# Token stage: third taps of two image rows stacked into pairs of half-width products

## The chip, the core and the metric

One core of one Trainium2 chip runs the whole kernel. The metric is the device time of one execution in microseconds (us): the median of several runs, and for the profile the time of the one execution that was profiled. TensorE (in the rows PE; its weight loads PEld) does the matrix products, ScalarE (ACT) the sigmoids, square roots and casts, VectorE (DVE) products with data, reciprocals and copies out of PSUM, GpSimd (POOL) sums, and SyncE (SP) issues nearly all DMAs.

## What is computed

The program is a vision block: a gated 3x3 convolution makes tokens, then comes attention, then a feed-forward block with token choice. The change touches only the tokens:

```python
t = _unfold3x3(x)          # [B, HW, C*9], B = 8, C = 64, H = W = 56, zero padding of 1
h1 = jax.nn.relu(jnp.einsum('bld,dc->blc', t, W1) + b1)
s = jax.nn.sigmoid(jnp.einsum('blc,cd->bld', h1, W2) + b2)
out = jnp.einsum('bld,dc->blc', t * s, W3) + b3
```

So each of the nine taps has a hidden product (64 channels to 64), a gate (64 to 64, then a sigmoid), a product of the gate with the tap's pixels, and an output product (64 to 64); hidden and output products are summed over the taps. Behind the tokens stand, in the same stage of the kernel, a layer norm over 64 channels, the q, k and v products and the rotary embedding.

## The kernel before

All is float32 in this stage. Two images form a pair (PAIRS = 4); with 64 channels each they fill 128 partitions. A tile is 8 image rows of a pair, 448 pixels (CT); seven tiles make a pair (CTILES), 28 tiles the stage (NT). A tile number is n, and n % 7 its place in the pair.

The pixels lie in SBUF in two forms. `x_both` has image 0 of the pair on partitions 0 to 63 and image 1 on 64 to 127. `x_taps[:, e]` has image e twice: on partitions 0 to 63 as it is, on 64 to 127 shifted by one pixel. So taps 0 and 1 of a kernel row, stacked to 128 channels, are one operand. `load_rows` issues five loads for each tile, one tile's rows of the next pair each time.

The nine taps are worked through in six units u (UNITS_T). For u = 0, 1, 2, taps 0 and 1 of kernel row u are stacked: two products, one for each image, with 64 output columns (hidden, L459; token, L505) or 64 rows of weights (gate, L481); each of the two uses half of TensorE's array. For u = 3, 4, 5 there is tap 2 of kernel row u - 3 for both images at once: one 128x128 product with block-diagonal weights (`w1b`, `w2b`, `w3b`; L464, L484, L509). Either way a tile has nine gates of 128x448, in the order s = 0 to 8 given by

```python
def gate_ops(u):
    return [2 * u, 2 * u + 1] if u < KS else [KS + u]
```

Each gate s goes through one chain: gate product to `gate_ps` (two buffers), sigmoid on ScalarE (L568) to `gate` (a ring of four), product with the tap on VectorE (L622) to `gated` (a ring of four), token product into `token_ps`, summed over the taps. A float32 product shows as two matmul instructions in the rows.

The order on every engine is written out by hand, tile by tile and slot by slot (slot u of UNITS_T). On TensorE, slot u of tile n issues the gate products of unit u; one or two units of the hidden products of tile n + 1; the token products of unit u - 1 (in slot 0, those of the last unit of tile n - 1); and parts of the norm and projection of earlier tiles, as `posts(n, u)` lists them: in slot 0 the k product of tile n - 2 (`product_stage` stage 3), in slot 1 the centring product with `centre_sb` of tile n - 1 (L288), in slot 2 the mean of its squares with `mean_sb` (L294), in slot 5 its q product (L305). After the last token product of a tile TensorE waits, in its own queue, for `gated_used`, and then raises `token_ready`. The value products (L314) come in slot 0 of three tiles of a pair. In the tile with n % 7 = 4 the centring and the mean come one slot later, and the 128 text tokens of the pair go through the same stages.

ScalarE runs in the same slots: the sigmoids, the square of the centred values (slot 1), the square root of the variance (L331, slot 2) with the casts of tile n - 2 to bfloat16 behind it, more casts in slot 4, and the relu of tile n + 1 (L560) ahead of the last sigmoid. Sigmoid and square root need different tables, which are loaded twice in a tile. VectorE takes the tokens of tile n - 1 out of `token_ps` (`take_up_tile`, L604) in slot 0, gates, turns k in slot 0 and q in slot 5 (L358), and after the gatings of slot 3 takes the reciprocal of the standard deviation (L345) and multiplies (L347).

SP issues for each tile the store of `h0`, the five row loads, the twelve stores of the q and k terms, and the value stores, in this order.

Of the kernel before, what the change touches and what calls it, by code (L numbers as in the profile page):

```python
# [50 lines left out]
UNITS_T = 2 * KS  # L51
# [22 lines left out]
def tokens(nc, x, txt, conv_w, conv_b, proj_w, tables, h0_out, q_terms, k_terms, v_blocks):  # L74
# [5 lines left out]
    with ExitStack() as ctx:  # L80
# [11 lines left out]
        x_taps = sbuf("x_taps", [P, 2, PH, PW])  # L92
        txt_in = sbuf("txt_in", [TXT, P])
        w1p_sb = sbuf("w1p_sb", [P, KS, C])
        w1b_sb = sbuf("w1b_sb", [P, KS, P])
        w2p_sb = sbuf("w2p_sb", [P, KS, P])
        w2b_sb = sbuf("w2b_sb", [P, KS, P])
        w3p_sb = sbuf("w3p_sb", [P, KS, C])
        w3b_sb = sbuf("w3b_sb", [P, KS, P])
# [4 lines left out]
        b2_sb = sbuf("b2_sb", [P, UNITS_T])  # L104
# [36 lines left out]
        piece_loaded = [sem(f"rows{n}_loaded") for n in range(CTILES)]  # L141
        values_set = sem("value_ones_set")
# [84 lines left out]
        for n in range(NT):  # L227
            for u in range(UNITS_T):
                if u == 0:
                    slots += [("v",) + v for v in values_at(n)]  # L230
                    values += values_at(n)
                slots += [(("q", "k")[stage - 2], m, turned) for m, stage in posts(n, u) if stage >= 2
                          for turned in range(2)]
# [6 lines left out]
        def gate_ops(u):  # L240
            return [2 * u, 2 * u + 1] if u < KS else [KS + u]

        def load_rows(eng, p, n):

            r0, r1 = n * IMG_ROWS, (n + 1) * IMG_ROWS if n < CTILES - 1 else PH
            a, b = r0 * PW, r1 * PW
            eng.dma_start(x_both[:].rearrange("p h w -> p (h w)")[:, a:b], x[p][:, a:b]).then_inc(piece_loaded[n], 16)
            for e in range(2):
                flat = x_taps[:, e].rearrange("p h w -> p (h w)")
                for half in range(2):  # L250
                    eng.dma_start(flat[C * half:C * (half + 1), a:b],
                                  x[p][C * e:C * (e + 1), a + half:b + half]).then_inc(piece_loaded[n], 16)

# [154 lines left out]
        with nc.Block(no_gpsimd_drain=True) as block:  # L408
            @block.sync
            def _(sp):  # L410
                load_rows(sp, 0, 0)
                load_rows(sp, 0, 1)
                for n in range(2, CTILES):
                    load_rows(sp, 0, n)
                load_text(sp, 0)
                for n in range(1, NT + 1):
                    pair, i = (n - 1) // CTILES, (n - 1) % CTILES
                    store_h0(sp, taken_before(n - 1), pair, i * CT, CT)
                    if pair + 1 < PAIRS:

                        sp.wait_ge(hidden_ready, n)
                        sp.wait_ge(gated_ready, SHIFTS * n)
                        load_rows(sp, pair + 1, i)
                    if n % CTILES == TEXT_AT:
                        text = POST[text_post(n)]
                        store_h0(sp, text[3], *text[0:3])
                        if pair + 1 < PAIRS:
                            load_text(sp, pair + 1)
                    if n >= 2:
                        store_parts(sp, POST_OF[n - 2])  # L430
                        if (n - 1) % CTILES == TEXT_AT:
# [12 lines left out]

            @block.tensor
            def _(pe):
                def hidden(n, u):
                    i = n % CTILES
                    r0 = i * IMG_ROWS
                    if u == 0:  # L450
                        if n == 0:
                            pe.wait_ge(w1_loaded, 16 * 3)
                        else:
                            pe.wait_ge(h1_ready, n)
                        for piece in range(i, min(i + 2, CTILES)):
                            pe.wait_ge(piece_loaded[piece], 16 * ROW_LOADS * (n // CTILES + 1))
                    if u < KS:
                        for e in range(2):
                            last = nc.tensor.matmul(hidden_ps[C * e:C * (e + 1), 0:CT], w1p_sb[:, u],  # L459
                                                    x_taps[:, e, r0 + u:r0 + u + IMG_ROWS, 0:W],  # L460
                                                    start=(u == 0), stop=False, skip_group_check=True)
                    else:
                        row = r0 + u - KS
                        last = nc.tensor.matmul(hidden_ps[:, 0:CT], w1b_sb[:, u - KS],  # L464
                                                x_both[:, row:row + IMG_ROWS, 2:2 + W],
                                                start=False, stop=(u == UNITS_T - 1), skip_group_check=True)
                    if u == UNITS_T - 1:
                        last.then_inc(hidden_ready, 1)

                def gates(n, u):  # L470
# [4 lines left out]
                    for s in gate_ops(u):  # L475
# [3 lines left out]
                        if u < KS:  # L479
                            e = s % 2  # L480
                            nc.tensor.matmul(gate_ps[:, g % 2, 0:CT], w2p_sb[C * e:C * (e + 1), u],  # L481
                                             h1[C * e:C * (e + 1), n % 2], start=True, stop=True).then_inc(gate_ready, 1)
                        else:
                            nc.tensor.matmul(gate_ps[:, g % 2, 0:CT], w2b_sb[:, u - KS], h1[:, n % 2],  # L484
                                             start=True, stop=True).then_inc(gate_ready, 1)
# [8 lines left out]
                def out_tokens(n, u):  # L494
# [5 lines left out]
                    for s in gate_ops(u):  # L500
                        g = n * SHIFTS + s
                        pe.wait_ge(gated_ready, g + 1)
                        if u < KS:
# [4 lines left out]
                        else:  # L508
                            last = nc.tensor.matmul(token_ps[:, 0:CT], w3b_sb[:, u - KS], gated[:, g % GATE_RING],  # L509
                                                    start=False, stop=(u == UNITS_T - 1), skip_group_check=True)  # L510
                        last.then_inc(gated_used, 1)
                    if u == UNITS_T - 1:
                        pe.wait_ge(gated_used, (n + 1) * SHIFTS)
                        nc.tensor.sem_inc(token_ready, 1)

                for u in range(UNITS_T):
                    hidden(0, u)
                for n in range(NT):
                    for u in range(UNITS_T):
                        gates(n, u)  # L520
                        if n + 1 < NT:
                            for h in ((0, 1), (2,), (3,), (4,), (5,), ())[u]:
# [5 lines left out]
                        elif n >= 1:  # L528
                            out_tokens(n - 1, UNITS_T - 1)
# [4 lines left out]
                out_tokens(NT - 1, UNITS_T - 1)  # L534
# [6 lines left out]
            def _(act):  # L541
                pieces = [(w1p_sb[:].rearrange("p s c -> p (s c)"), w1p, w1_loaded),
                          (w1b_sb[:].rearrange("p s c -> p (s c)"), w1b, w1_loaded), (b1_sb[:], b1, w1_loaded),
                          (w2p_sb[:].rearrange("p s c -> p (s c)"), w2p, w2_loaded),
                          (w2b_sb[:].rearrange("p s c -> p (s c)"), w2b, w2_loaded), (b2_sb[:], b2, w2_loaded),
                          (w3p_sb[:].rearrange("p s c -> p (s c)"), w3p, w3_loaded),
                          (w3b_sb[:].rearrange("p s c -> p (s c)"), w3b, w3_loaded), (b3_sb[:], b3, w3_loaded),
# [14 lines left out]
                def sigmoid(n, s):  # L562
# [4 lines left out]
                    u = s // 2 if s < 2 * KS else s - KS  # L567
# [6 lines left out]
                for n in range(NT):  # L574
                    for u in range(UNITS_T):
                        if u == UNITS_T - 1 and n + 1 < NT:
# [19 lines left out]
            def _(dve):  # L596
# [15 lines left out]
                def gating(n, s):  # L612
# [5 lines left out]
                    if s < 2 * KS:  # L618
                        taps = x_taps[:, s % 2, r0 + s // 2:r0 + s // 2 + IMG_ROWS, 0:W]
                    else:  # L620
                        taps = x_both[:, r0 + s - 2 * KS:r0 + s - 2 * KS + IMG_ROWS, 2:2 + W]
# [5 lines left out]
                for n in range(NT):  # L627
                    for u in range(UNITS_T):
# [994 lines left out]
def arranged(i):  # L1623
# [11 lines left out]

    def taps_in(w):

        return np.ascontiguousarray(np.stack([np.concatenate([w[:, KS * r], w[:, KS * r + 1]], 0) for r in range(KS)], 1).reshape(P, KS * C))

    def taps_out(w):  # L1640

        rows = np.stack([np.concatenate([w[:, KS * r], w[:, KS * r + 1]], 1) for r in range(KS)], 1).reshape(C, KS * P)
        return np.concatenate([rows, rows], 0)

    def third_tap(w):

        return np.ascontiguousarray(np.stack([two(w[:, KS * r + 2]) for r in range(KS)], 1).reshape(P, KS * P))
# [5 lines left out]
    def both(b):  # L1653
# [27 lines left out]
            [np.concatenate([b2[:, 0::KS], b2[:, 1::KS]], 0), np.concatenate([b2[:, 2::KS]] * 2, 0)], 1)),  # L1681
# [40 lines left out]
```

## Time and profile before

| | us |
|---|---|
| median of 3 runs | 4820.3 (4817.37 to 4822.45) |
| the profiled execution | 4811.98 |
| its span, first to last instruction | 4810.3 |
| 27 tiles of the token stage, first gate product of tile 0 to that of tile 27 | 687.74 |
| busy in the span: TensorE, VectorE, ScalarE | 4311.9, 3876.7, 3554.9 |

All times in the rows count from the span's start. The token stage comes first and ends at about 760; attention follows. A row of a timeline gives the start, the time from the start of the first to the end of the last of the instructions merged into it, the engine, the line in the kernel, the operation with output and input, how many instructions are merged, and in brackets how long the engine was idle ahead of it and who ended that. The ends of matmuls are modelled, so distances between starts are the better measure.

### The profile page before, as it was taken

The numbers are of one execution on the slowest core, as the hardware profiler recorded it, in microseconds if no ns is written. First come the engines' busy times: TensorE is split into PE (matmuls) and PEld (weight loads), VectorE is DVE, ScalarE is ACT, GpSimd is POOL, SyncE is SP. The second block draws the span as 40 slices with busy tenths as digits, with TensorE's granted clock in tenths as the row PEclk, the third lists the DMA queues.
The fourth block names the chain that finished last, engine by engine and source line by source line (L and its number), as shares of the span: only waits on it lengthen the run. The fifth ranks groups of instructions, "written<-read, shape, count | busy, mean of one in ns | idle before, by whom it ended". The sixth has DMA issues, their size and how long they took to land. (4 is left out here: it accounts for less than half of the span.)

```text
span 4810.3 us, 104863 instructions
## 1 busy us (share of the span) xinstructions
PE 4311.9 (90%) x42608; PEld 1497.7 (31%) x42608; DVE 3876.7 (81%) x4523; ACT 3554.9 (74%) x7172; POOL 595.0 (12%) x1086
## 2 busy tenths in 40 slices
PE   8888884799999999999999999999999999998893
PEld 2333331233333333333333333333333333332222
DVE  3444455899989989998999899899989998993675
ACT  3444441588888888888888888888888888887671
POOL 1222221110010011001000100010011001000220
PEclk9999995799999999999999999999999999999895
DMA  4333223100010010001000100010010000000324
GB/s 133 95 99 101 88 73 96 35 11 6 6 40 11 6 35 13 7 6 40 9 8 6 40 9 8 20 27 8 6 38 11 8 6 7 4 3 14 105 72 113
DMA packets 136804, 171.26 MB, mean 36 GB/s; under 512 B 27020, under 2 KB 111636, under 8 KB 135556
## 3 DMA queue, kind: packets, MB, share of 16 engines
q1 hardware_dynamic: 133588, 159.80, 12.1%
q8 instruction: 338, 5.54, 0.5%
q10 hardware_dynamic: 2736, 4.76, 0.3%
q14 instruction: 142, 1.16, 0.1%
HBM read 98.00 MB, written 65.65 MB: 34 GB/s over the span
## 5 line engine op out<-in xcount | busy, mean ns | idle before, releaser
L877 DVE TENSOR_REDUCE part_max<-max_scores 128x2 f32<-128x1024 f32 (+3 forms) x3024 | 3161.6, 1106 | 297.6 <-PE max_scores L835 203.1
L1004 ACT ACTIVATE probs<-scores 128x512 f32<-128x512 f32 (+4 forms) x6272 | 2993.6, 538 | 513.0 <-PE scores L1035 407.7
L1059 PE MATMUL out_acc<-probs,v_keys 128*32 128x256 f32 (+2 forms) x23424 | 1778.8, 375 | 0.4 <-POOL probs L984 0.4
L835 PE MATMUL max_scores<-k_rows,q_rows 48*128 48x512 bf16 (+3 forms) x6272 | 1116.5, 369 | 181.1 <-DVE part_max L877 111.3
L1035 PE MATMUL scores<-q_rows,k_rows 50*128 50x512 bf16 (+4 forms) x6272 | 1215.2, 351 | 53.4 <-ACT probs L1004 45.8
L984 POOL TENSOR_SCALAR_AFFINE_SELECT probs<-probs 128x256 f32<-128x256 f32 (+1 forms) x832 | 336.1, 404 | 3334.6 <-ACT probs L1004 3333.0
L835 PEld LDWEIGHTS max_scores<-k_rows,q_rows 48*128 48x128 bf16 x6272 | 296.1, 93 | 1263.2 <-DVE part_max L877 724.8
L1059 PEld LDWEIGHTS out_acc<-probs,v_keys 128*32 128x32 f32 x23424 | 461.1, 108 | 724.5 <-issue 612.6
L1035 PEld LDWEIGHTS scores<-q_rows,k_rows 50*128 50x128 bf16 x6272 | 470.8, 94 | 415.8 <-ACT probs L1004 245.5
L568 ACT ACTIVATE gate<-gate_ps,b_sb 128x448 f32<-128x448 f32 x252 | 148.3, 631 | 285.1 <-PE gate_ps L481 264.6
L842 PE MATMUL max_scores<-masks_sb 64*128 64x128 bf16 (+1 forms) x3264 | 208.7, 206 | 0.0
L622 DVE TENSOR_TENSOR gated<-gate,x_taps 128x448 f32<-128x448 f32 x168 | 107.2, 680 | 88.6 <-ACT gate L568 86.3
L842 PEld LDWEIGHTS max_scores<-masks_sb 64*128 64x128 bf16 (+1 forms) x3264 | 154.6, 98 | 40.3 <-issue 3.8
L622 DVE TENSOR_TENSOR gated<-gate,x_both 128x448 f32<-128x448 f32 x84 | 53.2, 657 | 129.4 <-ACT gate L568 129.4
L509 PE MATMUL token_ps<-gated,w3b_sb 128*128 128x448 f32 x168 | 89.4, 615 | 61.2 <-DVE gated L622 58.2
L1393 DVE RECIPROCAL rstd<-std 128x512 f32<-128x512 f32 (+1 forms) x28 | 85.9, 3067 | 36.3 <-ACT std L1311 36.3
L393 POOL TENSOR_TENSOR full<-rot 128x448 f32<-128x448 f32 (+1 forms) x64 | 68.6, 1074 | 332.2 <-DVEq L362 332.2
L1593 ACT COPY turned<-turned_ps 128x512 f32<-128x512 f32 (+1 forms) x28 | 16.3, 585 | 112.9 <-PE turned_ps L1582 89.9
L1319 ACT ACTIVATE hidden<-hidden_ps,ff_b_sb 128x512 f32<-128x512 f32 (+1 forms) x112 | 66.7, 646 | 36.9 <-PE hidden_ps L1262 36.6
L1004 ACT ACT_TABLE_LOAD x1 | 1.3, 1283 | 124.4 <-PEq L749 124.4
L345 DVE RECIPROCAL rstd<-std 128x448 f32<-128x448 f32 (+1 forms) x32 | 86.3, 2697 | 7.5 <-ACT std L331 6.9
L481 PE MATMUL gate_ps<-h,w2p_sb 64*128 64x448 f32 x336 | 88.5, 600 | 2.7 <-ACT h L560 2.2
(121 smaller groups left out, 2196.0 us busy)
## 6 DMA issues: line engine op xcount, KB each, us to landing
q_terms_dram<-q_st SPq DMA_DIRECT2D x168, 112.0 KB
q_rows<-q_terms_dram SPq DMA_DIRECT2D x160, 96.0 KB, 2.2
v_keys<-v_blocks_dram SPq DMA_DIRECT2D x16, 832.0 KB, 9.6
v_blocks_dram<-v_st SPq DMA_DIRECT2D x24, 512.0 KB, 3.4
x_taps<-in_x SPq DMA_DIRECT2D x96, 116.0 KB, 2.9
k_rows<-k_terms_dram SPq DMA_DIRECT2D x32, 306.0 KB, 6.7
k_terms_dram<-k_st SPq DMA_DIRECT2D x168, 56.0 KB
h_dram<-h SPq DMA_DIRECT2D x28, 224.0 KB, 1.9
```

The source lines that it names most:

```text
L345: nc.vector.reciprocal(rstd[:, 0:w], std[:, 0:w]).then_inc(rstd_ready, 1)
L481: nc.tensor.matmul(gate_ps[:, g % 2, 0:CT], w2p_sb[C * e:C * (e + 1), u], h1[C * e:C * (e + 1), n % 2], start=True, stop=True).then_inc(ga ...
L509: last = nc.tensor.matmul(token_ps[:, 0:CT], w3b_sb[:, u - KS], gated[:, g % GATE_RING], start=False, stop=(u == UNITS_T - 1), skip_group_ ...
L568: nc.scalar.activation(gate[:, g % GATE_RING], gate_ps[:, g % 2, 0:CT], ACT.Sigmoid, bias=b2_sb[:, u:u + 1]).then_inc(sigmoid_ready, 1)
L622: nc.vector.tensor_tensor(gated[:, g % GATE_RING].rearrange("p (h w) -> p h w", h=IMG_ROWS), gate[:, g % GATE_RING].rearrange("p (h w) -> ...
L835: last = nc.tensor.matmul(max_scores[to:to + m, n % M_RING, v, 0:keys], q_rows[rows, g, p, q0:q0 + m], k_rows[rows, u // BU % KEY_RING, g, ...
L842: last = nc.tensor.matmul(max_scores[to:to + m, n % M_RING, v, keys - m + HALF * half:keys], masks_sb[rows, 1 + 2 * half, 0:m], masks_sb[r ...
L877: nc.vector.tensor_reduce(part_max[0:m, u % 2, i, :, p, c], max_scores[0:m, n % M_RING, :, 0:keys], AX_X, ALU.max).then_inc(max_used, 1)
L984: nc.gpsimd.affine_select(block_probs, block_probs, [[0, GKV], [1, keys]], ALU.is_ge, 0.0, base=0, channel_multiplier=-1).then_inc(p_maske ...
L1004: nc.scalar.activation(probs[0:keys, k % P_RING, s, o:width[t]], scores[0:keys, (GH * k + s) % S_RING, o:width[t]], ACT.Exp, scale=float(H ...
L1035: nc.tensor.matmul(scores[0:keys, n % S_RING, o:width[t]], k_rows[rows, u // BU % KEY_RING, g, j * P:j * P + keys], q_rows[rows, g, p, beg ...
L1059: last = nc.tensor.matmul(out_acc[VW * s:VW * s + VW, lo:hi], v_keys[0:keys, u // BU % KEY_RING, g, j, v * VW:(v + 1) * VW], probs[0:keys, ...
```

## The change

The third tap of kernel rows 0 and 1 (taps 2 and 5) become a fourth stacked unit. Its operand is a new tile, `x_thirds`: for each image, its rows on partitions 0 to 63 and the same image shifted by one row on 64 to 127, so that one column offset of 2 gives tap 2 of kernel row 0 above and of kernel row 1 below. It is a ring of three pieces of 8 image rows, loaded from DRAM for each tile by four loads (`load_thirds`). Only tap 2 of kernel row 2 is left as a block-diagonal product. So there are five units (PAIRED = 4 stacked, and LAST_UNIT = 4), while the slots stay six (SLOTS_T). The hidden products of tile n + 1 stand in slots 0, 0, 1, 2, 3; the token products of the last unit move from slot 0 of the next tile to slot 5, together with the wait for `gated_used`; the relu moves from slot 5 to slot 4, still ahead of the last sigmoid. Slot 3 now holds two gates, slot 4 one, slot 5 none. The weights `w1b`, `w2b`, `w3b` shrink to one block each, and `w1p`, `w2p`, `w3p` grow by one. SP issues the four loads ahead of the row loads of each tile, two to three tiles before they are used, and three such groups among the first row loads.

```diff
-UNITS_T = 2 * KS
+PAIRED = KS + 1
+LAST_UNIT = PAIRED
+SLOTS_T = 2 * KS
+THIRD_RING = 3
...
+        x_thirds = sbuf("x_thirds", [P, THIRD_RING, 2, IMG_ROWS, PW])
...
         def gate_ops(u):
-            return [2 * u, 2 * u + 1] if u < KS else [KS + u]
+            return [2 * u, 2 * u + 1] if u < PAIRED else [2 * PAIRED] if u == LAST_UNIT else []
...
+        def load_thirds(eng, n):
+
+            r = n % THIRD_RING
+            for e in range(2):
+                flat = x_thirds[:, r, e].rearrange("p h w -> p (h w)")
+                for half in range(2):
+                    a = (n % CTILES * IMG_ROWS + half) * PW
+                    eng.dma_start(flat[C * half:C * (half + 1)],
+                                  x[n // CTILES][C * e:C * (e + 1), a:a + IMG_ROWS * PW]).then_inc(thirds_loaded[r], 16)
...
                 load_rows(sp, 0, 0)
                 load_rows(sp, 0, 1)
+                load_thirds(sp, 0)
                 for n in range(2, CTILES):
                     load_rows(sp, 0, n)
+                    if n < THIRD_RING + 1:
+                        load_thirds(sp, n - 1)
...
                     store_h0(sp, taken_before(n - 1), pair, i * CT, CT)
+                    sp.wait_ge(hidden_ready, n)
+                    sp.wait_ge(gated_ready, SHIFTS * n)
+                    if n + THIRD_RING - 1 < NT:
+                        load_thirds(sp, n + THIRD_RING - 1)
                     if pair + 1 < PAIRS:
-
-                        sp.wait_ge(hidden_ready, n)
-                        sp.wait_ge(gated_ready, SHIFTS * n)
                         load_rows(sp, pair + 1, i)
...
-                    if u < KS:
+                    if u == KS:
+                        pe.wait_ge(thirds_loaded[n % THIRD_RING], 16 * 4 * (n // THIRD_RING + 1))
+                    if u < PAIRED:
                         for e in range(2):
-                            last = nc.tensor.matmul(hidden_ps[C * e:C * (e + 1), 0:CT], w1p_sb[:, u],
-                                                    x_taps[:, e, r0 + u:r0 + u + IMG_ROWS, 0:W],
+                            taps = x_taps[:, e, r0 + u:r0 + u + IMG_ROWS, 0:W] if u < KS else x_thirds[:, n % THIRD_RING, e, :, 2:2 + W]
+                            last = nc.tensor.matmul(hidden_ps[C * e:C * (e + 1), 0:CT], w1p_sb[:, u], taps,
                                                     start=(u == 0), stop=False, skip_group_check=True)
...
-                    for u in range(UNITS_T):
+                    for u in range(SLOTS_T):
                         gates(n, u)
                         if n + 1 < NT:
-                            for h in ((0, 1), (2,), (3,), (4,), (5,), ())[u]:
+                            for h in ((0, 1), (2,), (3,), (4,), (), ())[u]:
                                 hidden(n + 1, h)
                         if u >= 1:
                             if u == 1 and n % CTILES == TEXT_AT:
                                 turn_text(n)
                             out_tokens(n, u - 1)
-                        elif n >= 1:
-                            out_tokens(n - 1, UNITS_T - 1)
...
-                out_tokens(NT - 1, UNITS_T - 1)
                 product_stage(pe, POST_OF[NT - 2], 3)
...
-                    for u in range(UNITS_T):
-                        if u == UNITS_T - 1 and n + 1 < NT:
+                    for u in range(SLOTS_T):
+                        if u == LAST_UNIT and n + 1 < NT:
                             relu(n + 1)
...
                     if s < 2 * KS:
                         taps = x_taps[:, s % 2, r0 + s // 2:r0 + s // 2 + IMG_ROWS, 0:W]
+                    elif s < 2 * PAIRED:
+                        taps = x_thirds[:, n % THIRD_RING, s % 2, :, 2:2 + W]
                     else:
-                        taps = x_both[:, r0 + s - 2 * KS:r0 + s - 2 * KS + IMG_ROWS, 2:2 + W]
+                        taps = x_both[:, r0 + KS - 1:r0 + KS - 1 + IMG_ROWS, 2:2 + W]
```

## Rows read from the trace of the kernel before

**Rows 1.** Busy time by stretch, 27 tiles; after the engines come clock, DMA share, GB/s.

```profile
22.25:709.99 687.74, 609.61 (x1989) 222.22 (x1989) 337.97 (x514) 317.32 (x507) 169.08 (x174) 0.97 0.32 93
```

**Rows 2.** Busy time by tile: length; PE, PEld, DVE, ACT, POOL; clock.

```profile
82.65:108.84 26.19, 23.07 (x71) 8.11 (x70) 12.09 (x18) 11.38 (x18) 6.30 (x6) 0.94 0.29 81
...
215.73:242.43 26.70, 23.54 (x88) 9.28 (x87) 14.15 (x28) 11.38 (x18) 6.30 (x6) 1.00 0.34 104
242.43:266.11 23.68, 20.95 (x67) 7.09 (x67) 11.99 (x16) 11.38 (x18) 6.31 (x6) 1.00 0.31 90
...
395.90:424.11 28.21, 25.05 (x87) 9.71 (x86) 13.36 (x28) 11.38 (x18) 6.31 (x6) 0.94 0.32 99
...
656.08:686.30 30.22, 26.25 (x93) 10.59 (x92) 15.39 (x26) 14.95 (x24) 8.39 (x10) 0.94 0.17 48
```

**Rows 3.** Timeline of TensorE over the tile at 242.43.

```profile
242.43 1.02 PE L481 MATMUL gate_ps<-h,w2p_sb 64*128 64x448 f32 x4
...
245.03 1.02 PE L509 MATMUL token_ps<-gated,w3b_sb 128*128 128x448 f32 x2
246.36 1.69 PE L305 MATMUL proj_ps<-normed,wk_sb 128*64 128x448 f32 x4 [0.30 <-PE token_ps L509]
247.97 1.02 PE L481 MATMUL gate_ps<-h,w2p_sb 64*128 64x448 f32 x4
...
250.58 1.02 PE L288 MATMUL norm_ps<-h,centre_sb 128*128 128x448 f32 x2
251.53 1.02 PE L481 MATMUL gate_ps<-h,w2p_sb 64*128 64x448 f32 x4
252.48 1.02 PE L464 MATMUL hidden_ps<-x_both,w1b_sb 128*128 128x448 f32 x2
253.43 0.97 PE L505 MATMUL token_ps<-gated,w3p_sb 128*64 128x448 f32 x4
254.34 1.02 PE L294 MATMUL norm_ps<-square,mean_sb 128*128 128x448 f32 x2
...
263.66 1.02 PE L509 MATMUL token_ps<-gated,w3b_sb 128*128 128x448 f32 x2 [2.28 <-DVE gated L622]
264.51 1.67 PE L305 MATMUL proj_ps<-normed,wq_sb 128*128 128x448 f32 x4
266.11 0.65 PE L481 MATMUL gate_ps<-h,w2p_sb 64*128 64x448 f32 x2
```

**Rows 4.** Timeline of all engines, the same tile, ScalarE and VectorE.

```profile
255.39 0.64 ACT L331 ACTIVATE std<-norm_ps,eps_sb 128x448 f32<-128x448 f32 x1 [0.35 <-PE norm_ps L294]
...
258.26 1.16 ACT L568 ACTIVATE gate<-gate_ps,b_sb 128x448 f32<-128x448 f32 x2
...
258.92 0.63 DVE L622 TENSOR_TENSOR gated<-gate,x_both 128x448 f32<-128x448 f32 x1 [4.51 <-ACT gate L568]
...
259.47 2.95 DVE L345 RECIPROCAL rstd<-std 128x448 f32<-128x448 f32 x1
...
262.45 0.62 DVE L347 TENSOR_TENSOR normed<-norm_ps,rstd 128x448 f32<-128x448 f32 x1
262.99 1.15 DVE L622 TENSOR_TENSOR gated<-gate,x_both 128x448 f32<-128x448 f32 x2
```

**Rows 5.** Timeline of TensorE at the end of tile 11.

```profile
314.37 1.02 PE L509 MATMUL token_ps<-gated,w3b_sb 128*128 128x448 f32 x2 [1.24 <-DVE gated L622]
317.89 3.27 PE L305 MATMUL proj_ps<-normed,wq_sb 128*128 128x448 f32 x4 [2.50 <-DVE normed L347]
```

**Rows 6.** DMA issues by line, of the page: KB each, us to landing.

```profile
x_taps<-in_x SPq DMA_DIRECT2D x96, 116.0 KB, 2.9
```

**Rows 7.** Waits of SP's queue, 60 to 735: us in total, times, longest.

```profile
SPq L259 <- DVE h L604: 139.8, 22, 17.0
```

**Rows 8.** Busy time by stretch, the first 30 us.

```profile
0.00:30.00 30.00, 14.23 (x48) 4.92 (x48) 2.38 (x5) 6.04 (x8) 6.29 (x6) 1.00 0.98 282
```

More of the change, by code:

```diff
@@ L92, in tokens @@
         x_taps = sbuf("x_taps", [P, 2, PH, PW])
+        x_thirds = sbuf("x_thirds", [P, THIRD_RING, 2, IMG_ROWS, PW])
         txt_in = sbuf("txt_in", [TXT, P])
[L94 to L99, printed above, removed]
+        w1p_sb = sbuf("w1p_sb", [P, PAIRED, C])
+        w1b_sb = sbuf("w1b_sb", [P, P])
+        w2p_sb = sbuf("w2p_sb", [P, PAIRED, P])
+        w2b_sb = sbuf("w2b_sb", [P, P])
+        w3p_sb = sbuf("w3p_sb", [P, PAIRED, C])
+        w3b_sb = sbuf("w3b_sb", [P, P])
         wq_sb = sbuf("wq_sb", [P, 2, P])
@@ L103, in tokens @@
         b1_sb = sbuf("b1_sb", [P, 1])
-        b2_sb = sbuf("b2_sb", [P, UNITS_T])
+        b2_sb = sbuf("b2_sb", [P, PAIRED + 1])
         b3_sb = sbuf("b3_sb", [P, 1])
@@ L141, in tokens @@
         piece_loaded = [sem(f"rows{n}_loaded") for n in range(CTILES)]
+        thirds_loaded = [sem(f"third_taps{r}_loaded") for r in range(THIRD_RING)]
         values_set = sem("value_ones_set")
@@ L456, in hidden @@
                             pe.wait_ge(piece_loaded[piece], 16 * ROW_LOADS * (n // CTILES + 1))
-                    if u < KS:
+                    if u == KS:
+                        pe.wait_ge(thirds_loaded[n % THIRD_RING], 16 * 4 * (n // THIRD_RING + 1))
+                    if u < PAIRED:
                         for e in range(2):
-                            last = nc.tensor.matmul(hidden_ps[C * e:C * (e + 1), 0:CT], w1p_sb[:, u],
-                                                    x_taps[:, e, r0 + u:r0 + u + IMG_ROWS, 0:W],
+                            taps = x_taps[:, e, r0 + u:r0 + u + IMG_ROWS, 0:W] if u < KS else x_thirds[:, n % THIRD_RING, e, :, 2:2 + W]
+                            last = nc.tensor.matmul(hidden_ps[C * e:C * (e + 1), 0:CT], w1p_sb[:, u], taps,
                                                     start=(u == 0), stop=False, skip_group_check=True)
                     else:
[L463 to L467, printed above, removed]
+                        row = r0 + KS - 1
+                        last = nc.tensor.matmul(hidden_ps[:, 0:CT], w1b_sb[:], x_both[:, row:row + IMG_ROWS, 2:2 + W],
+                                                start=False, stop=True, skip_group_check=True)
                         last.then_inc(hidden_ready, 1)
@@ L478, in gates @@
                             pe.wait_ge(sigmoid_ready, g - 1)
-                        if u < KS:
+                        if u < PAIRED:
                             e = s % 2
@@ L483, in gates @@
                         else:
-                            nc.tensor.matmul(gate_ps[:, g % 2, 0:CT], w2b_sb[:, u - KS], h1[:, n % 2],
+                            nc.tensor.matmul(gate_ps[:, g % 2, 0:CT], w2b_sb[:], h1[:, n % 2],
                                              start=True, stop=True).then_inc(gate_ready, 1)
@@ L502, in out_tokens @@
                         pe.wait_ge(gated_ready, g + 1)
-                        if u < KS:
+                        if u < PAIRED:
                             e = s % 2
@@ L508, in out_tokens @@
                         else:
-                            last = nc.tensor.matmul(token_ps[:, 0:CT], w3b_sb[:, u - KS], gated[:, g % GATE_RING],
-                                                    start=False, stop=(u == UNITS_T - 1), skip_group_check=True)
+                            last = nc.tensor.matmul(token_ps[:, 0:CT], w3b_sb[:], gated[:, g % GATE_RING],
+                                                    start=False, stop=True, skip_group_check=True)
                         last.then_inc(gated_used, 1)
-                    if u == UNITS_T - 1:
+                    if u == LAST_UNIT:
                         pe.wait_ge(gated_used, (n + 1) * SHIFTS)
                         nc.tensor.sem_inc(token_ready, 1)
-                for u in range(UNITS_T):
+                for u in range(PAIRED + 1):
                     hidden(0, u)
                 for n in range(NT):
-                    for u in range(UNITS_T):
+                    for u in range(SLOTS_T):
                         gates(n, u)
                         if n + 1 < NT:
-                            for h in ((0, 1), (2,), (3,), (4,), (5,), ())[u]:
+                            for h in ((0, 1), (2,), (3,), (4,), (), ())[u]:
                                 hidden(n + 1, h)
@@ L542, in _ @@
                 pieces = [(w1p_sb[:].rearrange("p s c -> p (s c)"), w1p, w1_loaded),
-                          (w1b_sb[:].rearrange("p s c -> p (s c)"), w1b, w1_loaded), (b1_sb[:], b1, w1_loaded),
+                          (w1b_sb[:], w1b, w1_loaded), (b1_sb[:], b1, w1_loaded),
                           (w2p_sb[:].rearrange("p s c -> p (s c)"), w2p, w2_loaded),
-                          (w2b_sb[:].rearrange("p s c -> p (s c)"), w2b, w2_loaded), (b2_sb[:], b2, w2_loaded),
+                          (w2b_sb[:], w2b, w2_loaded), (b2_sb[:], b2, w2_loaded),
                           (w3p_sb[:].rearrange("p s c -> p (s c)"), w3p, w3_loaded),
-                          (w3b_sb[:].rearrange("p s c -> p (s c)"), w3b, w3_loaded), (b3_sb[:], b3, w3_loaded),
+                          (w3b_sb[:], w3b, w3_loaded), (b3_sb[:], b3, w3_loaded),
                           (centre_sb[:], centre, norm_loaded), (mean_sb[:], mean, norm_loaded),
@@ L566, in sigmoid @@
                         act.wait_ge(gated_ready, g - GATE_RING + 1)
-                    u = s // 2 if s < 2 * KS else s - KS
+                    u = s // 2
                     nc.scalar.activation(gate[:, g % GATE_RING], gate_ps[:, g % 2, 0:CT], ACT.Sigmoid,
@@ L574, in _ @@
                 for n in range(NT):
-                    for u in range(UNITS_T):
-                        if u == UNITS_T - 1 and n + 1 < NT:
+                    for u in range(SLOTS_T):
+                        if u == LAST_UNIT and n + 1 < NT:
                             relu(n + 1)
@@ L627, in _ @@
                 for n in range(NT):
-                    for u in range(UNITS_T):
+                    for u in range(SLOTS_T):
                         if u == 0 and n >= 1:
@@ L1633, in two @@
         return o
+    paired_taps = [(KS * r, KS * r + 1) for r in range(KS)] + [(KS - 1, 2 * KS - 1)]
     def taps_in(w):
-        return np.ascontiguousarray(np.stack([np.concatenate([w[:, KS * r], w[:, KS * r + 1]], 0) for r in range(KS)], 1).reshape(P, KS * C))
+        return np.ascontiguousarray(np.stack([np.concatenate([w[:, a], w[:, b]], 0) for a, b in paired_taps], 1).reshape(P, PAIRED * C))
     def taps_out(w):
-        rows = np.stack([np.concatenate([w[:, KS * r], w[:, KS * r + 1]], 1) for r in range(KS)], 1).reshape(C, KS * P)
+        rows = np.stack([np.concatenate([w[:, a], w[:, b]], 1) for a, b in paired_taps], 1).reshape(C, PAIRED * P)
         return np.concatenate([rows, rows], 0)
     def third_tap(w):
-        return np.ascontiguousarray(np.stack([two(w[:, KS * r + 2]) for r in range(KS)], 1).reshape(P, KS * P))
+        return np.ascontiguousarray(two(w[:, SHIFTS - 1]))
     def both_halves(rows):
@@ L1680, in arranged @@
         "b2": np.ascontiguousarray(np.concatenate(
-            [np.concatenate([b2[:, 0::KS], b2[:, 1::KS]], 0), np.concatenate([b2[:, 2::KS]] * 2, 0)], 1)),
+            [np.stack([np.concatenate([b2[:, a], b2[:, b]]) for a, b in paired_taps], 1), np.tile(b2[:, SHIFTS - 1:], (2, 1))], 1)),
         "b3": both(i["L0_tok_b3"]),
```

## The prediction

> **What bounds the kernel now.** The change lies in the token stage alone, so I read that stage. First the busy time by stretch: in the 688 us of its 27 whole tiles TensorE is busy 610 us, VectorE 338, ScalarE 317 [rows 1]. By shares TensorE is the bound, and one would price the change by TensorE's work. But the shares are not the order. So I read one ordinary tile in order of time, on three engines: the tile at 242.43, which takes 23.68 us [rows 2 to 4]. Its times below count from its first gate product.
>
> The reader is to see two halves. In the first, to the product with `mean_sb` at 11.91, TensorE never waits except 0.30 us at 3.63: the last token product is at 2.60 and the next product, L305 for K, starts 1.33 later, though a product is normally followed after 0.85 (263.66 to 264.51) [rows 3]. There TensorE waits in its own queue for `gated_used`, that is, for its own product to come out.
>
> The second half is a chain over three engines [rows 3, 4]: mean 11.91; square root L331 at 12.96 (1.05 later); sixth sigmoid 15.83 (2.87 later: root, two casts, a table load); gating L622 16.49 (0.66); reciprocal L345 17.04 (0.55); L347 20.02 (2.98); next gating 20.56 (0.54); its token product 21.23 (0.67), before which TensorE idled 2.28 us; Q products 22.08; next tile 23.68. The reciprocal stands on VectorE between the gating of tap 6 and that of tap 7, and token products are issued in order, so TensorE waits for it.
>
> Then the clock. In tiles of equal work the period is not equal: 26.70 at a granted clock of 1.00 and 28.21 at 0.94 [rows 2]. In 12 of the 27 tiles the mean clock is below 1.00 (the first and the last of them are shown) [rows 2]. Over all 27 it is 0.97 [rows 1], so some 0.03 x 687.74 = 20.6 us are lost, 1.7 for each of the 12; the pair of equal tiles gives 1.51. In the tile before 321.09, the four Q instructions take 3.27 instead of 1.67, 1.60 more, just double [rows 3, 5]: the lower of the two levels, 1.2 for 2.4 GHz, after TensorE had idled 1.24 and 2.50 with one product between [rows 5]. I price a fall at 1.6.
>
> **The change, part by part.** Three of the six units of each of the three products were single 128-wide products; two of these become a pair, whose halves run side by side (four instructions in the time of two: 0.97 and 1.02 us) [rows 3]. Hidden, gate and token products have five units instead of six. The sigmoids and gatings stay nine, at the same sizes.
>
> *First half.* The last token product moves from the next tile's first slot to slot 5, so the 1.33 disappears here: mean at 10.58. In slot 2 the hidden product becomes a pair: gates to mean takes 2.81 now; slot 1, with pairs throughout, takes 2.61 from gates to centre [rows 3]. So 0.20 less: mean at 10.38. All this is TensorE's own pace. Nothing new is late: the sigmoids start 1.05 after their gates and VectorE waits for them.
>
> *Second half.* Slot 3 now gates two taps, 6 and 7, ahead of the reciprocal. Root 11.43, sigmoid 6 at 14.30, gatings 14.96 and 15.49 (0.53 for the second, from the pair of 1.15 less 0.62), reciprocal 16.04, L347 19.02, gating of tap 8 19.56, token product 20.23. From mean to this product it is 9.85 instead of 9.32. Here the wait for `gated_used` is now met: Q products after 1.33 instead of 0.85, 21.56. Next tile after 1.60: 23.16. What stands behind that wait is the Q product and every later product; its price lies between 0 (hidden under the weight load) and 0.48; I take 0.48, the row of the same wait.
>
> So the tile takes 23.16 for 23.68, 0.52 less, though TensorE has three units (2.6 us) less to do. The rest becomes waiting: the single gate product of tap 8 waits for sigmoid 6 until about 15.0 (idle 0.8), and the last token product from 17.1 to 20.23 (idle 3.1): 3.9 for 2.28. Tiles with values or text hold the same links; I take 0.52 for all 28, in sum -15.
>
> *The clock.* This waiting meets the falls. Twelve is the lower bound, 28 the upper. Two idle times of 0.8 and 3.1 near each other are nearest to the tile of [rows 5], 1.24 and 2.50; its four likes, one in each pair of images, all fell, of the other tiles 8 in 23. I take 22 falls, ten more: +16, with ends 0 and +26.
>
> *Loads.* Four loads of 116 KB for each tile, as big as those of `x_taps`, 2.9 us from issue to landing [rows 6]. They are issued a tile and more ahead of use. SP, which issues them ahead of `load_rows` and the term stores, spends some 0.6 us on each, 28 x 2.4 = 68 us in all; it waited 140 us for `h` alone [rows 7], so it has the room: 0. If that cover were gone, 2.4 for a tile would be the price. At the start, where the DMA engines are 0.98 busy at 282 GB/s [rows 8], 464 KB more come ahead of row piece 2, and 256 KB of weights fewer ahead of the first products: -0.9 to +1.7, taken as +1.
>
> *End.* After the last tile one single token product (0.85) is no longer in front of K: -1.
>
> Sum: -15 + 16 + 1 - 1 = +1 on the profiled execution's 4811.98. The median of the runs, 4820.3, lies 8.3 above that execution; the same difference on it gives **4821**.
>
> **Where a page stands against it.** The Trainium skill, TensorEngine Tiling (Array Packing), section PSUM Bottleneck, says that packing speeds up TensorE and not the engines that empty PSUM, which may become the bottleneck. Read as throughput the rule would leave this gain whole, about -71, since ScalarE and VectorE are busy 11.38 and 11.99 of 23.68 [rows 2]; read from the order of the rows, the emptying binds by its latency and leaves -15.
>
> **Rivals.**
> 1. *TensorE is the bound, and the gain whole*: 3 units x 0.85 x 28 = -71, 4749. For it: 90% busy. Against it: 2.28 idle in each tile, and a reciprocal that stays ahead of the last gating. 0.06.
> 2. *The clock falls as often as before*: -15, 4805. For it: falls came after only 8 of 23 ordinary idle times, and a new period meets them otherwise. Against: the idle time is longer by two thirds. 0.21.
> 3. *Slower: the clock falls in every tile*: 16 more at 1.6 to 1.7, +26 - 15 = +11, 4831; with the wait for `gated_used` dearer or the walk 0.2 short, 4837. Decided from about 27 falls on (or 24, if the walk is 0.2 short). For it: TensorE works some 2 of 6 us ahead of the last product. The Trainium skill, TensorE: Matmul & The Clock Gate, section A second HAM failure mode, says that TensorE idling briefly but often between groups of matmuls has its clock swing and loses throughput; the trace of before agrees with 12 falls. 0.19.
> 4. *Third taps late or stores held up by SP*: the price is 2.4 for a tile at most, 4888 if in each; a few tiles more likely, 4835. Against: the 140 us. 0.04.
>
> The forecast itself, 17 to 26 falls, has 0.50, with its own range 4812 to 4829.
>
> **How the numbers follow.** 0.2%, 9.6 us, is about what a measurement of this kernel can tell from no change. Faster: rivals 1 and 2, 0.27. Slower: 3 and 4, 0.23. Same: 0.50. Range: the forecast's, widened to rival 2 below (4805, and 1 for the start) and to rival 3 above with its dearer end: 4804 to 4837; left out are rival 1 and the far ends of the others.
>
> **What would show it.** Right: in an ordinary tile two gatings, then L345, then one gating; TensorE idle about 3 us before the last token product and under 1 before the gate product of tap 8; 23.2 us a tile at clock 1.00 and 24.8 with a fall; mean clock over the stage about 0.95; 0.3 us idle before the Q products, none before K. Wrong: idle before the last token product under 2 (then rival 1), a clock of 0.97 (rival 2), 0.94 or less (rival 3), TensorE waiting for `x_thirds` (rival 4). If the matmuls of a pair ran one after the other, the hidden pair from `x_thirds` would show more than 1.0 for four.

## The result, and the profile after

The changed kernel takes 4839.5 us in the median of 8 runs (4826.5 to 4848.8), the kernel before 4819.9: ratio 1.0041, interval 1.0032 to 1.005. That is 19.6 us slower, outside the stated range (4804 to 4837), on the side of rival 3. The profiled execution took 4841.8, with a span of 4840.0; it lies 2.3 above its median, that of the kernel before 8.0 below its own, so the two profiles differ by more than the medians do.

First the busy time by stretch of the changed kernel: all 27 whole tiles, then the 25 from tile 2 on (length; TensorE, its weight loads, VectorE, ScalarE, GpSimd; granted clock; DMA share and GB/s).

```profile
22.47:736.12 713.65, 591.54 (x1990) 200.62 (x1991) 340.52 (x514) 317.03 (x507) 169.26 (x174) 0.90 0.37 109
64.46:736.12 671.66, 557.53 (x1875) 190.59 (x1875) 325.32 (x493) 300.40 (x482) 169.26 (x174) 0.91 0.36 106
```

The 27 tiles take 713.65 for 687.74 [rows 1], though TensorE is busy 18 us less; the clock is 0.90 for 0.97, and 0.94 or less was the sign given for rival 3. By tile, in the same view: tile 0, the first and the last of the 25 later tiles, an ordinary one, and one in which the text is turned.

```profile
22.47:43.75 21.28, 16.70 (x54) 4.64 (x55) 5.36 (x10) 7.08 (x11) 0.00 (x0) 0.76 0.93 247
...
64.46:90.00 25.54, 21.36 (x68) 6.64 (x67) 12.15 (x17) 11.38 (x18) 6.30 (x6) 0.88 0.34 97
...
441.22:466.48 25.26, 21.05 (x68) 6.64 (x67) 11.96 (x16) 11.38 (x18) 6.30 (x6) 0.91 0.44 135
466.48:493.31 26.83, 22.27 (x71) 7.35 (x70) 12.50 (x18) 11.38 (x18) 6.31 (x6) 0.88 0.39 111
...
710.88:736.12 25.24, 21.06 (x67) 6.65 (x67) 11.97 (x16) 11.76 (x20) 7.33 (x8) 0.91 0.30 93
```

All 25 later tiles stand below 1.00 (of the first two, tile 0 does); before, 12 of 27 did [rows 2]. Now the ordinary tile at 441.22 on TensorE, in order of time.

```profile
441.22 1.62 PE L500 MATMUL gate_ps<-h,w2p_sb 64*128 64x448 f32 x4
...
452.08 1.02 PE L309 MATMUL norm_ps<-square,mean_sb 128*128 128x448 f32 x2
453.03 1.02 PE L500 MATMUL gate_ps<-h,w2p_sb 64*128 64x448 f32 x4
...
456.69 1.02 PE L503 MATMUL gate_ps<-h,w2b_sb 128*128 128x448 f32 x2 [0.79 <-ACT gate L584]
457.64 1.21 PE L524 MATMUL token_ps<-gated,w3p_sb 128*64 128x448 f32 x4
461.94 1.02 PE L528 MATMUL token_ps<-gated,w3b_sb 128*128 128x448 f32 x2 [3.09 <-DVE gated L640]
463.29 3.26 PE L320 MATMUL proj_ps<-normed,wq_sb 128*128 128x448 f32 x4 [0.33 <-PE token_ps L528]
466.48 1.02 PE L500 MATMUL gate_ps<-h,w2p_sb 64*128 64x448 f32 x4
```

And ScalarE and VectorE in the same stretch.

```profile
456.00 1.16 ACT L584 ACTIVATE gate<-gate_ps,b_sb 128x448 f32<-128x448 f32 x2
456.67 1.16 DVE L640 TENSOR_TENSOR gated<-gate,x_thirds 128x448 f32<-128x448 f32 x2 [4.31 <-ACT gate L584]
...
457.75 2.94 DVE L360 RECIPROCAL rstd<-std 128x448 f32<-128x448 f32 x1
...
460.72 0.62 DVE L362 TENSOR_TENSOR normed<-norm_ps,rstd 128x448 f32<-128x448 f32 x1
461.27 0.62 DVE L640 TENSOR_TENSOR gated<-gate,x_both 128x448 f32<-128x448 f32 x1
```

This is the order foreseen: two gatings, the reciprocal, one gating; from the mean to the last token product 9.86 us (9.85 in the working); idle times of 0.79 and 3.09 (0.8 and 3.1); 1.35 from the token product to the Q products (1.33). Behind it the Q products take 3.26 instead of 1.67 [rows 3], at half the clock: 1.59 more, just what a fall was priced at. But the tile takes 25.26, 2.10 more than the 23.16 of the walk. The other 0.5 stands at its start, where the fall of the tile before it reaches over the boundary: the first gate products take 1.62 for 1.02, and the mean stands at 10.86 instead of 10.38.

At the start, TensorE's hidden products of tile 1 wait for a row piece (the timeline of TensorE, tile 0); before, tile 0 had no such wait and took 15.54 us, as the second row, from the busy time by stretch of the kernel before, shows.

```profile
28.03 3.25 PE L481 MATMUL hidden_ps<-x_taps,w1p_sb 128*64 128x448 f32 x8 [3.80 <-DMA x_taps<-in_x]
```

```profile
22.25:37.79 15.54, 15.17 (x53) 5.34 (x53) 4.73 (x8) 7.30 (x11) 0.00 (x0) 1.00 0.89 252
```

### The profile page after: what moved, and what is told of

The parts are those of the page before. It is cut to its first block and busy times, and to the rows that moved or that the text cites. A ratio compares the mean times of both kernels' runs of the same rounds, so it can differ in the third digit from the quotient of the medians.

```text
span 4840.0 us, 104982 instructions
## 1 busy us (share of the span) xinstructions
PE 4294.6 (89%) x42608; PEld 1475.5 (30%) x42608; DVE 3879.4 (80%) x4523; ACT 3554.7 (73%) x7172; POOL 595.2 (12%) x1086
## 5 line engine op out<-in xcount | busy, mean ns | idle before, releaser
L500 PE MATMUL gate_ps<-h,w2p_sb 64*128 64x448 f32 x448 | 121.9, 623 | 2.5 <-ACT h L576 2.2
L373 DVE TENSOR_TENSOR rot<-proj_ps,cos_sb 128x448 f32<-128x448 f32 (+1 forms) x64 | 36.9, 577 | 104.8 <-PE proj_ps L320 104.8
L640 DVE TENSOR_TENSOR gated<-gate,x_thirds 128x448 f32<-128x448 f32 x56 | 35.5, 676 | 104.9 <-ACT gate L584 104.9
L524 PE MATMUL token_ps<-gated,w3p_sb 128*64 128x448 f32 x448 | 111.8, 553 | 1.5 <-DVE h L618 1.5
L528 PE MATMUL token_ps<-gated,w3b_sb 128*128 128x448 f32 x56 | 37.0, 751 | 84.0 <-DVE gated L640 84.0
L320 PE MATMUL proj_ps<-normed,wq_sb 128*128 128x448 f32 (+1 forms) x128 | 91.9, 866 | 21.4 <-DVE normed L362 14.4
```

The costliest lines, as they stand in the source:

```text
L320: nc.tensor.matmul(proj_ps[0:rows, n % 2, 0:w], w_sb[:, turned], normed[:, t0:t0 + w], start=True, stop=True).then_inc(proj_ready, 1)
L524: last = nc.tensor.matmul(token_ps[C * e:C * (e + 1), 0:CT], w3p_sb[:, u], gated[:, g % GATE_RING], start=(u == 0), stop=False, skip_group ...
L640: nc.vector.tensor_tensor(gated[:, g % GATE_RING].rearrange("p (h w) -> p h w", h=IMG_ROWS), gate[:, g % GATE_RING].rearrange("p (h w) -> ...
```

## Experiments

Three theories: *clock* (the longer idle time lets the granted clock fall, and that is the loss), *loads* (the loads of `x_thirds` are the loss), *order* (the reciprocal's place on VectorE holds the gain back). Each ratio is to the kernel before, run on the same chip.

### The idle time filled, in both kernels

```diff
+                def fill(n, count):
+                    if n + 1 < NT:
+                        pe.wait_ge(h1_ready, n + 2)
+                        for _ in range(count):
+                            nc.tensor.matmul(hidden_ps[:, 0:CT], w1b_sb[:], h1[:, n % 2], start=True, stop=True)
...
+                            if u == 5:
+                                fill(n, 3)
                             out_tokens(n, u - 1)
+                            if u == 5 and late(n):
+                                fill(n, 2)
```

The kernel before got the same with counts of 2 (1 where `late(n)`), then 2.

> The changed kernel with three products more in slot 5 of each tile, ahead of the last token product, into a buffer that is free then (and two more ahead of the Q products in the tile with n % 7 = 4); nobody reads them. Three take 0.95 + 0.75 + 0.75 = 2.45 us of the 3.09 that TensorE idles there, so the chain over ScalarE and VectorE keeps its length. Theory clock (the loss comes from the granted clock, which falls after that idle time in nearly every tile and often for 6.8 us): the falls are gone from the ordinary tiles, a tile takes 23.2 us, the 25 tiles from tile 2 on take about 620 us instead of 672, and the time is 4785 to 4800. Theory loads (the loss comes from the loads of x_thirds, at the start and while they run): no change, 4835 to 4845.

> The kernel before with two such products in slot 5 of each tile, ahead of the token product of tap 7, in the 2.28 us that TensorE idles there (one there and two ahead of the Q products in the tile with n % 7 = 4). Theory clock: the 12 falls are gone, 20.6 us, every ordinary tile takes 23.68: 4796 to 4804. Theory loads says nothing of it; if the price of a fall was wrong, the time stays near 4820.

The filled changed kernel took 4793.1 (ratio 0.9945, 0.993 to 0.996), 46 us less for work that nobody reads; the filled kernel before 4800.0 (0.9961, 0.9946 to 0.9976), 18 less than the 4818.4 beside it. Both lie inside the expectation of the clock theory; the loads, unchanged, cannot be the main loss. The 25 tiles from tile 2 on, first of the filled changed kernel, with an ordinary tile of it and that tile's end on TensorE:

```profile
66.86:686.26 619.40, 573.81 (x2041) 202.16 (x2041) 326.04 (x493) 300.29 (x482) 169.38 (x174) 1.00 0.39 114
```

```profile
414.11:437.22 23.11, 21.39 (x73) 7.00 (x72) 12.10 (x16) 11.37 (x18) 6.32 (x6) 1.00 0.42 122
```

```profile
431.07 2.52 PE L539 MATMUL hidden_ps<-h,w1b_sb 128*128 128x448 f32 x6
434.23 1.02 PE L528 MATMUL token_ps<-gated,w3b_sb 128*128 128x448 f32 x2 [0.64 <-DVE gated L650]
435.55 1.74 PE L320 MATMUL proj_ps<-normed,wq_sb 128*128 128x448 f32 x4 [0.30 <-PE token_ps L528]
```

then of the kernel before as it was, and of it filled:

```profile
58.96:709.99 651.03, 575.20 (x1876) 209.97 (x1875) 322.87 (x493) 300.25 (x482) 169.08 (x174) 0.97 0.31 90
```

```profile
61.45:693.18 631.73, 596.52 (x1983) 223.36 (x1982) 323.58 (x493) 300.21 (x482) 169.11 (x174) 1.00 0.32 93
```

With the clock at 1.00 in both, the change is worth 631.73 - 619.40 = 12.3 us over 25 tiles, 0.49 a tile (0.52 foreseen). The three unread products L539 fill the gap; the last token product still waits for the gating, so the chain was not shortened; the Q products take 1.74.

### One unread product instead of three

```diff
-                                fill(n, 3)
+                                fill(n, 1)
...
-                            if u == 5 and late(n):
-                                fill(n, 2)
```

> The changed kernel with one such product in slot 5 ahead of the last token product (0.95 us of the 3.09), so that TensorE idles some 2.1 us there, about what the kernel before idles (2.28); two waits of 0.8 us stay around it. Theory clock: the falls come as in the kernel before, in 8 to 16 of the tiles, and last 3.4 us for the most part: 4805 to 4822. If what matters is not the length of this idle time but the shorter waits around it, the falls stay as they are and so does the time, 4835 to 4840.

4823.3 (1.0015, 1.0005 to 1.0024), just above the clock theory's range: most of the loss against the kernel before is gone, but not as much as the length of this one idle time would say. In the profile the idle time is 2.14, shorter than the 2.28 of the kernel before [rows 3], and yet 18 of the 25 tiles stand below 1.00, more than the 8 to 16 expected, and the clock over them is 0.94 for 0.97:

```profile
64.55:713.12 648.57, 560.45 (x1925) 190.07 (x1924) 325.87 (x493) 300.03 (x482) 169.13 (x174) 0.94 0.37 109
```

So the length of this one idle time does not decide alone. The wait of 0.78 a little earlier is the likeliest other part, but this is argued and not shown: the two kernels also differ in the 0.33 ahead of the Q products and in the products between, and no run changes one of these by itself. Both parts of the expectation hold in part.

### The reciprocal ahead of the gatings, in both kernels

```diff
+                        for m in norms(n, u) if u >= 3 else ():
+                            vector_stage(dve, m, 1)
                         for s in gate_ops(u):
                             gating(n, s)
...
-                        for m in norms(n, u):
+                        for m in norms(n, u) if u < 3 else ():
                             vector_stage(dve, m, 1)
```

> The changed kernel with the reciprocal and the product behind it ahead of the gatings of their slot on VectorE, not behind them. Theory order (the gain of the fifth unit is held back by the reciprocal in front of the last gating): reciprocal at 12.1, L347 at 15.1, gatings 15.6, 16.2 and 16.7, last token product 17.7, Q products 19.0, next tile 20.6 us instead of 23.2; TensorE idles under 1 us at a time, so the falls go too: 4715 to 4750. If the loads set the pace, the time stays above 4800.

> The kernel before with the same two instructions moved ahead of the gatings of their slot. Theory order: reciprocal 13.6, gating of tap 6 at 17.2, of tap 7 at 17.7; TensorE then has no long wait, and a tile takes 22.0 us by its own products instead of 23.68; the falls go: 4745 to 4770, 15 to 40 us above the changed kernel in the same order, which is what the fifth unit is worth when TensorE sets the pace (half or more of 28 x 1.4 = 39). If the two are equal, the pairs bring nothing in any order.

The changed kernel takes 4729.3 so (0.9815, 0.98 to 0.9829), the kernel before 4744.8 (0.9845, 0.9829 to 0.9862): the first inside its range, the second at the lower edge of its own. VectorE, then TensorE in an ordinary tile of the changed kernel (first gate product at 378.42, next tile at 399.04):

```profile
390.41 2.95 DVE L360 RECIPROCAL rstd<-std 128x448 f32<-128x448 f32 x1 [1.45 <-ACT std L346]
393.40 0.62 DVE L362 TENSOR_TENSOR normed<-norm_ps,rstd 128x448 f32<-128x448 f32 x1
393.94 1.15 DVE L640 TENSOR_TENSOR gated<-gate,x_thirds 128x448 f32<-128x448 f32 x2
395.02 0.62 DVE L640 TENSOR_TENSOR gated<-gate,x_both 128x448 f32<-128x448 f32 x1
```

```profile
394.61 1.50 PE L524 MATMUL token_ps<-gated,w3p_sb 128*64 128x448 f32 x4 [0.30 <-DVE gated L640]
396.04 1.02 PE L528 MATMUL token_ps<-gated,w3b_sb 128*128 128x448 f32 x2
397.37 1.74 PE L320 MATMUL proj_ps<-normed,wq_sb 128*128 128x448 f32 x4 [0.30 <-PE token_ps L528]
```

In the changed kernel VectorE idled 4.31 us ahead of the gatings of slot 3. The reciprocal now runs in that time, as soon as the root is there, with 1.45 us of idle time left; TensorE's idle time of 3.09 is gone, and the tile takes 20.6 us. In the kernel before, the same tile takes 21.8:

```profile
385.69:407.47 21.78, 20.68 (x67) 7.17 (x66) 12.91 (x16) 11.38 (x18) 6.81 (x6) 1.00 0.33 92
```

The order theory holds for both. Behind tile 0 the falls are gone but for the tiles with n % 7 = 4: there all four are left in the changed kernel, one in the kernel before. The expectation that the pairs are then worth half or more of 39 us failed: they gave 15.4 in the medians. An ordinary tile gives 1.16 us of the 1.4 foreseen; the start (see below) takes 5.4 back, and the four tiles with n % 7 = 4 take 3.7 more together.

### The start, and the loads by themselves

The rotary tables come later:

```diff
-                          (wv_sb[:], wv, proj_loaded), (cos_sb[:], cos, tables_loaded), (sin_sb[:], sin, tables_loaded),
+                          (wv_sb[:], wv, proj_loaded),
...
                         load_thirds(sp, n - 1)
+                    if n == THIRD_RING:
+                        sp.dma_start(cos_sb[:], cos).then_inc(tables_loaded, 16)
+                        sp.dma_start(sin_sb[:], sin).then_inc(tables_loaded, 16)
                 load_text(sp, 0)
```

> The changed kernel with the loads of the rotary tables (3.3 MB) issued by SP behind the rows of tile 3 instead of by ScalarE at 10 us, so that the row pieces do not share the DMA engines with them. Theory loads at the start (in tile 0 TensorE waits 3.8 us for a row piece that now stands behind x_thirds, and its clock stays low): the wait goes, tile 0 takes about 16 us instead of 21.3, 4 to 6 us in all: 4833 to 4836. If the clock alone makes the loss, nothing, 4839.

The kernel before with `load_thirds` and its ring added (each group waits for the group before it in its place of the ring), and with SP's two waits ahead of them as in the changed kernel, nothing else:

> The kernel before with the ring of x_thirds and all its loads, which nobody reads. Theory clock: the loads cost what tile 0 waits, 4 to 6 us with the low clock there, and nothing in the later tiles: 4822 to 4828. Theory loads (they are the loss): 4835 to 4842.

The first took 4836.0 (1.0031, 1.0019 to 1.0043): where the loads at the start were to put it, and not at 4839, but its interval and that of the changed kernel (1.0032 to 1.005) overlap. The second took 4824.2 (1.0008, 0.9999 to 1.0017), inside the range of the clock theory, which also has the loads cost something at the start and nothing later. The medians alone do not settle 3 to 5 us; tile 0 in the traces does. Tile 0 with the tables later, then tile 0 of the kernel before with the loads:

```profile
21.67:36.99 15.32, 14.16 (x55) 4.26 (x55) 5.38 (x10) 7.08 (x11) 0.00 (x0) 1.00 1.04 330
```

```profile
22.51:43.11 20.60, 16.39 (x53) 5.63 (x53) 4.73 (x8) 7.30 (x11) 0.00 (x0) 0.83 0.93 262
```

The loads alone make tile 0 5.1 us longer (15.54 before), and in the changed kernel the later tables take 6.0 off it (21.28 to 15.32); of these 4.35 are left at the start of tile 2, since now the clock falls in tile 1. In the changed kernel, with the tables early or late, no product waits for `x_thirds`, nor for any other load behind tile 0.

### Together

Order and start together:

> The changed kernel with the reciprocal ahead of the gatings of its slot and with the rotary tables loaded later: both edits together. If the two prices add, 4 to 6 us less than with the order alone: 4722 to 4727, the fastest of all.

4728.5 (0.9811, 0.9798 to 0.9824): in the medians the two do not add, 0.8 us less than the order alone, though tile 0 took 15.3 us for 20.95. The runs of each lie 6 to 8 us apart, and all that follows the 27 tiles, almost the same work in every version, took between 4095 and 4114 us in the eleven profiled executions; so a price of 5 is hardly to be seen in the whole time. Then with three unread products in the tile with n % 7 = 4 alone (`if u == 5 and late(n): fill(n, 3)`):

> The changed kernel with the reciprocal ahead of the gatings, the rotary tables loaded later, and three unread products ahead of the last token product in the tiles with n % 7 = 4 alone, where TensorE still idles 3.25 us and the clock falls. Theory clock: these four falls go, each worth 0.5 to 1.6 us: 2 to 6 us less than without, 4722 to 4727. If a fall costs nothing there, since VectorE is waited for anyway, 4728.

4719.9 (0.9795, 0.978 to 0.9809), 8.6 less in the medians, and 97.5 us under the kernel before beside it (4817.4): the lowest median, though its interval overlaps that of the version without the three products. The traces are clearer: the 25 tiles take 7.6 us less, more than the 2 to 6 expected, for the four tiles take 26.00 instead of 27.15 to 28.42, and two of the tiles behind them 0.5 less. The 25 tiles without and with the three products:

```profile
55.78:621.81 566.03, 518.71 (x1875) 175.41 (x1874) 326.27 (x493) 300.27 (x482) 169.69 (x174) 0.98 0.42 123
```

```profile
55.12:613.55 558.43, 521.27 (x1899) 177.25 (x1898) 326.43 (x493) 300.05 (x482) 169.72 (x174) 1.00 0.43 125
```

## Why the prediction was wrong, step by step

The walk through the tile was right to some hundredths: the first half shortened, the reciprocal still in front of the last gating, and two idle times where one had been. With the clock at 1.00 the 25 tiles are worth -12.3, against 25 x 0.52 = -13.

The step that failed is the term of the clock, "22 falls, ten more: +16, with ends 0 and +26". The filled kernels give its size: the clock costs the changed kernel 671.66 - 619.40 = 52.3 us in the 25 tiles and the kernel before, whose same tiles from 58.96 to 709.99 take 651.03, 651.03 - 631.73 = 19.3. The difference is +33.0, above the upper end. The medians of the whole kernel agree: filling gave back 46.4 and 18.4 in them, and tile 0 of the filled kernels is 3.2 and 1.5 longer (24.45 for 21.28, 17.04 for 15.54), so by them the difference is 49.6 - 19.9 = 29.7.

Both factors were low. The number: all 25 tiles fell, and tile 0 by its wait, not 22 of 28. The price: in the kernel before a fall cost 19.3 / 12 = 1.6, just as priced, but in the changed kernel 52.3 / 25 = 2.1. The clock, read in steps of 0.2 us, shows why: each of the 12 falls of the kernel before lasted 3.4 us; of the 25 of the changed kernel 13 lasted 3.4, and 12 lasted 6.8, from the idle time ahead of the last token product or of the Q products into the first products of the next tile. One of each kind, first that between the tiles at 412.36 and 441.22, then that at the end of the latter:

```profile
435.70:442.40 6.70, 6.29 (x10) 2.18 (x10) 1.53 (x4) 0.00 (x0) 0.31 (x1) 0.50 0.16 44
462.95:466.30 3.35, 3.02 (x5) 1.17 (x4) 0.62 (x1) 0.00 (x0) 0.00 (x0) 0.50 0.88 311
```

I had taken the price from falls after an idle time of 2.28 and carried it to one of 3.09 with 0.79 ahead of it. For the number, the tile of [rows 5], whose likes all fell, was the right neighbour, and I took less than it said. Why some falls lasted twice as long is open: the tiles at 412.36 and 441.22 both idle 0.79 and 3.09 ahead of theirs.

A second term was off in size as well: the start, "-0.9 to +1.7, taken as +1", was 21.28 - 15.54 = +5.7. I had counted bytes; but the row piece that now stands behind `x_thirds` was issued at about 10 us, with the rotary tables, and shared the DMA engines with them. TensorE waited 3.80 us, and its clock was 0.76 in that tile. The kernel with the tables later shows that it was their company: without them the wait is gone.

The end was -2.0 for -1: from the first gate product of tile 27 to the first instruction of the next stage on TensorE 86.76 us, 88.74 before. The token stage of the profiled executions is so 5.74 - 0.24 + 20.63 - 1.98 = +24.15 longer (tile 0; tile 1 and the first gate product together; the 25; the end); in the medians of the whole kernel 19.6. The rest of the profiled execution was another 5.6 longer, in stages that were not changed; that lies within the 19 us between the eleven profiled executions from tile 27 on (4095 to 4114).

Rival 3, with 0.19, was the right mechanism, but its 4831 was 8.5 us too low, and its dearer end of 4837 was 2.5 too low for another reason than the one that it gave. Rival 1 fell: TensorE is not the bound in this order; with the reciprocal ahead it comes near it, 19.24 busy of 20.62. Rival 4 fell with the kernel that only loads, and with no wait for `x_thirds` in the changed one. The Trainium skill, TensorEngine Tiling (Array Packing), section PSUM Bottleneck, says that packing speeds up TensorE and not the engines that empty PSUM. The trace agrees as to the order of the work, not as to throughput: VectorE is busy 11.96 of 25.26 us, and the saved products turned into idle time, 0.79 and 3.09 for 2.28.

## What to carry to other kernels

A saving on an engine that waits for a chain over other engines becomes idle time, and on TensorE it could cost more than the saving, because the granted clock fell after it: here 33.0 us against 12.3. Look for what stands in the chain first. Here two instructions on VectorE in another order were worth 1.6% in the kernel before, and with them the pairs paid (1.9% together); as the change stood, they cost 0.4%. To price a clock that falls, fill the idle time with products that nobody reads: the time that this gives back is the price, and the chain stays as it is.

## What the runs showed of the hardware that was not expected

Work that nobody reads made a kernel faster: 4839.5 to 4793.1 by three products a tile, 2.5 us in each, chiefly since the Q products behind them then took 1.74 us instead of 3.26. After the longer idle time the low level not only came in every tile but lasted 6.8 us instead of 3.4 in about half of them. And a single unread product, which left 2.14 us idle, did less than the length of that idle time promised.
